# Tile 1 of a two-sided feature network in one transfer and three pieces, in place of two transfers and four pieces

## The chip, the cores and the metric

One core of one Trainium2 chip. The metric is the device time of one execution in microseconds. The engines are TensorE (PE in the profile; its weight loads are PEld), VectorE (DVE), ScalarE (ACT), GpSimd (POOL) and SyncE (SP), which issues most transfers. A transfer is split by rows over the core's 16 DMA engines and counts as landed when all sixteen have reported.

## What is computed

```python
B, IN, H = 512, 5120, 256
wh = jnp.clip(white_features @ W_ft.T, 0.0, 1.0)     # 512x5120 @ 5120x256
bh = jnp.clip(black_features @ W_ft.T, 0.0, 1.0)
x = jnp.concatenate([wh, bh], axis=1)
x = jax.nn.relu(x @ W1.T + b1)                       # 512 -> 32
x = jax.nn.relu(x @ W2.T + b2)                       # 32 -> 32
evaluation = x @ W3.T + b3                           # 32 -> 1
return evaluation * side_to_move[:, None]
```

All in float32. Nearly all work is in the first two products.

## The kernel before

The host lays `W_ft.T`, white and black beside each other as `packed`, 5120 rows of 1280 columns (256 of weights, 512 of white, 512 of black). The contraction runs over the rows, in 40 tiles of 128 rows; tile t is 640 KB. For each tile TensorE multiplies in three parts: a float32 number is split in a rounded `high` (fp32r) and the rest, `low`, and high x high, high x low and low x high are summed in PSUM (banks `acc`, one for each side and half of the weights). That is 12 matmuls of 512 columns for a tile (`tile`, `tile_in_pieces`, both through `product`, L481).

- SP loads `raw`, a ring of 12 tiles (`RAW_RING`). The first `EARLY` tiles come in two transfers each (L231), split as `ARRIVALS` says; the other tiles of the first 12 in one each (L233); tile 12 and later reuse a slot (L241) once DVE has made the low part of the tile that lay there.
- ACT rounds: `high` from `raw` by an activation (`split_high`, L284).
- DVE subtracts: `low` = `raw` - `high` (`split_low`, L330). `high` and `low` are rings of 8 tiles (`RING`), and ACT waits on `tile_used` before it writes into a slot again.
- The first `FINE` = 4 tiles go in pieces, so that PE can begin on part of a tile. Of these DVE also rounds the weights itself (L377) as soon as they land, beside ACT. `PIECES` holds the pieces of each tile. For the first `EARLY` tiles they are the weights, the two halves of white, and black; for the rest of the four the weights, white and black. `COMES_IN` says which of a tile's two transfers brings which piece. `tile_in_pieces` takes the features piece by piece in that order: high x high once the piece is rounded, low x high once the weights' low part is there, high x low once the piece's own low part is.
- From tile 8 on, pairs of tiles marked S in `PAIRS` are multiplied by seven block products instead of eight (`seven`, L522 to L524): DVE makes sums of blocks (`make_sums`, L340 to L357), ACT rounds them (L310), and DVE makes their low part, `sums_low` (L399). In the pairs marked D, POOL's queue brings the low part's features by an accumulating transfer (L268).
- The last pair is multiplied bank by bank (`grouped`, L576), then clipped, and the three small layers follow.

The lines that set the pieces and transfers of the first tiles:

```python
EARLY = 2
PIECES = [[W_COLS, slice(H, H + BATCH // 2), slice(H + BATCH // 2, H + BATCH), BLACK]] * EARLY \
    + [[W_COLS, WHITE, BLACK]] * (FINE - EARLY) + [[WHOLE]] * (RING - FINE)

ARRIVALS = [[slice(0, H + BATCH // 2), slice(H + BATCH // 2, ROW)]] * EARLY
COMES_IN = [[0, 0, 1, 1]] * EARLY
```

Before, tiles 0 and 1 thus come as 256 KB (weights and the first half of white, packets of 2,048 bytes) and 384 KB (the other half and black, packets of 3,072 bytes).

Of the kernel before, what the change touches and what calls it, by code (L numbers as in the profile page):

```python
# [54 lines left out]

SINGLES = slice(P, H + BATCH)
FINE = 4
EARLY = 2
PIECES = [[W_COLS, slice(H, H + BATCH // 2), slice(H + BATCH // 2, H + BATCH), BLACK]] * EARLY \
    + [[W_COLS, WHITE, BLACK]] * (FINE - EARLY) + [[WHOLE]] * (RING - FINE)  # L60

ARRIVALS = [[slice(0, H + BATCH // 2), slice(H + BATCH // 2, ROW)]] * EARLY
COMES_IN = [[0, 0, 1, 1]] * EARLY
PARAMS_AT_ONCE = 4
# [595 lines left out]
```

## Time and profile before

| | |
|---|---|
| Time, median of 3 runs | 115.04 us (114.75 to 115.22) |
| The profiled execution's own time | 115.1 us |
| Its span, first to last instruction | 113.3 us |
| TensorE busy | 110.0 us, 97% |
| VectorE busy | 103.0 us, 91% |
| ScalarE busy | 76.3 us, 67% |
| Moved by DMA | 31.63 MB, mean 279 GB/s |

A timeline row gives the start in microseconds from the span's start, the time to the group's end, the engine, the line, the operation, what it writes and reads, the shape and the count; in square brackets the idle time of the engine before it and what ended it. Ends of matmuls are modelled, so that they overlap; what counts is the distance of their starts. A DVE or ACT instruction's time overlaps a little with the next one's in the same way. In a row by windows the engines' busy time comes first, then the granted TensorE clock as a share of full speed, the mean busy share of the 16 DMA engines (it can read above 1) and GB/s.

### The profile page before, as it was taken

Reading aid. Unit: us, or ns where it says so; the run is one execution under the profiler, and the core shown is the slowest. Engines: PE = TensorE matmul, PEld = TensorE weight load, DVE = VectorE, ACT = ScalarE, POOL = GpSimd, SP = SyncE. Lnnn points to the kernel's source line nnn. Section 1 sums busy time; section 2 is a strip of 40 time slices with the busy share of each in tenths; the row PEclk is TensorE's granted clock in tenths of the full one; section 3 lists DMA queues with packets and bytes.
Section 4 is the critical chain, followed back from the end, with each engine's and each line's share of the span. In section 5 each row is a group of like instructions: output and inputs, shape, how many; then the busy total and the mean of one; then the engine's idle time right before and its main releaser. Section 6 shows DMA issues by size and latency. Waiting matters only on the chain.

```text
span 113.3 us, 1440 instructions
## 1 busy us (share of the span) xinstructions
PE 110.0 (97%) x519; PEld 88.8 (78%) x519; DVE 103.0 (91%) x137; ACT 76.3 (67%) x76; POOL 19.9 (18%) x34
## 2 busy tenths in 40 slices
PE   5999999999999999999999999999999999999992
PEld 2688888888888888888888888778888888777870
DVE  0569799999999999999999999999999999979862
ACT  4436787589889954999905999999905999400000
POOL 2000000000006800037200038238100033000600
PEclk9999999999999999999999999999999999999999
DMA  3999999999999999999999999999997009900000
GB/s 81 300 375 423 425 418 419 407 416 414 412 418 414 368 280 291 346 412 411 280 289 309 414 425 405 285 287 310 325 267 149 18 3 159 201 7 6 0 0 1
DMA packets 8014, 31.63 MB, mean 279 GB/s; under 512 B 1328, under 2 KB 1336, under 8 KB 8008
## 3 DMA queue, kind: packets, MB, share of 16 engines
q1 hardware_dynamic: 6056, 26.22, 58.3%
q0 software_dynamic: 1952, 5.33, 24.3%
q8 instruction: 4, 0.07, 0.2%
q14 instruction: 2, 0.02, 0.0%
HBM read 31.54 MB, written 0.00 MB: 278 GB/s over the span
## 4 chain that ended last, share of the span: by engine, by line
PE 97%; DVE 1%; issue 0%
PE acc L481 49%; PE p L522 7%; PE p L524 7%; PE p L523 7%; PE acc L523 5%; PE acc L524 5%; PE acc L522 5%; PE acc L576 4%; PE acc L477 2%; PE p L475 1%; PE p L576 1%; PE p L589 1%; PE p L622 0%; PE p L596 0%; PE p L627 0%
## 5 line engine op out<-in xcount | busy, mean ns | idle before, releaser
L284 ACT ACTIVATE high<-raw 128x1280 fp32r<-128x1280 f32 (+3 forms) x46 | 44.6, 1001 | 8.1 <-DMA raw<-packed 7.8
L330 DVE TENSOR_TENSOR low<-raw,high 128x1280 fp32r<-128x1280 f32 (+3 forms) x36 | 32.9, 949 | 2.6 <-ACT high L284 2.0
L310 ACT ACTIVATE sums_high<-sums 128x1280 fp32r<-128x1280 f32 x18 | 22.4, 1269 | 12.3 <-DVE sums L357 11.1
L399 DVE TENSOR_TENSOR sums_low<-sums,sums_high 128x1280 fp32r<-128x1280 f32 x18 | 26.0, 1482 | 0.0
L481 PE MATMUL acc<-high 128*128 128x512 f32 (+1 forms) x84 | 25.5, 385 | 0.0
L481 PE MATMUL acc<-high,low 128*128 128x512 f32 (+1 forms) x84 | 25.2, 382 | 0.0
L481 PE MATMUL acc<-low,high 128*128 128x512 f32 (+1 forms) x84 | 25.1, 380 | 0.0
L268 POOL DMA_DIRECT2D low<-packed x10 | 9.1, 907 | 76.2 <-ACT low L299 76.2
L481 PEld LDWEIGHTS acc<-high 128*128 128x128 f32 x84 | 15.6, 191 | 3.7 <-DVE high L377 0.7
L481 PEld LDWEIGHTS acc<-high,low 128*128 128x128 f32 x84 | 15.7, 191 | 3.0
L481 PEld LDWEIGHTS acc<-low,high 128*128 128x128 f32 x84 | 15.7, 191 | 3.0
L349 DVE TENSOR_TENSOR sums<-raw 128x1024 f32<-128x1024 f32 x9 | 11.0, 1220 | 0.1
L522 PE MATMUL p<-sums_high 128*128 128x512 f32 x27 | 10.8, 399 | 0.0
L299 ACT ACTIVATE low<-raw 128x1024 fp32r<-128x1024 f32 x10 | 10.5, 1046 | 0.3 <-DMA raw<-packed 0.3
L524 PE MATMUL p<-sums_high,sums_low 128*128 128x512 f32 x27 | 10.5, 390 | 0.0
L523 PE MATMUL p<-sums_low,sums_high 128*128 128x512 f32 x27 | 10.5, 390 | 0.0
L340 DVE TENSOR_TENSOR sums<-raw,sums 128x512 f32<-128x512 f32 (+1 forms) x18 | 8.0, 483 | 0.0
L340 DVE TENSOR_TENSOR sums<-sums,raw 128x512 f32<-128x512 f32 (+1 forms) x18 | 8.0, 483 | 0.0
L522 PEld LDWEIGHTS p<-sums_high 128*128 128x128 f32 x27 | 5.1, 188 | 1.9 <-DVE sums_low L399 1.0
L524 PEld LDWEIGHTS p<-sums_high,sums_low 128*128 128x128 f32 x27 | 5.1, 188 | 1.1
L523 PEld LDWEIGHTS p<-sums_low,sums_high 128*128 128x128 f32 x27 | 5.1, 188 | 0.9
L409 DVE TENSOR_TENSOR low<-raw,high 128x2560 fp32r<-128x2560 f32 x2 | 5.6, 2820 | 0.0
(83 smaller groups left out, 122.5 us busy)
## 6 DMA issues: line engine op xcount, KB each, us to landing
raw<-packed SPq DMA_DIRECT2D x38, 640.0 KB, 17.1
low<-packed POOLq DMA_DIRECT2D x10, 512.0 KB, 10.2
raw<-packed SPq DMA_DIRECT2D x2, 384.0 KB, 4.6
raw<-packed SPq DMA_DIRECT2D x2, 256.0 KB, 3.5
w_sb<-w1t POOLq DMA_DIRECT2D x1, 64.0 KB, 11.4
w_diag<-w2t POOLq DMA_DIRECT2D x4, 4.0 KB, 10.4
w_diag<-w3t POOLq DMA_DIRECT2D x4, 0.1 KB, 10.3
b_col<-b POOLq DMA_DIRECT2D x4, 0.1 KB, 10.3
```

The costliest lines, as they stand in the source:

```text
L268: gpsimd.dma_start(low[:, t % RING, BOTH], packed_v[:, t, BOTH], accum_op=ALU.add).then_inc(raw_added[t % RING], 16)
L284: nc.scalar.activation(high[:, t % RING, cols], raw[:, t % RAW_RING, cols], ACT.Copy).then_inc(high_ready, 1)
L299: nc.scalar.activation(low[:, t % RING, BOTH], raw[:, t % RAW_RING, BOTH], ACT.Copy, scale=-1.0).then_inc(negated, 1)
L310: nc.scalar.activation(sums_high[:, b, cols], sums[:, cols], ACT.Copy).then_inc(sums_high_ready, 1)
L330: nc.vector.tensor_tensor(low[:, s, cols], raw[:, t % RAW_RING, cols], high[:, s, cols].bitcast(f32), ALU.subtract).then_inc(low_ready, 1)
L340: nc.vector.tensor_tensor(dst, in0, in1, op).then_inc(sum_made, 1)
L349: nc.vector.tensor_tensor(t13, raw[:, u:u + 2, BLACK], raw[:, u, BOTH].rearrange("p (i n) -> p i n", i=2), ALU.subtract).then_inc(sum_made, 1)
L399: nc.vector.tensor_tensor(sums_low[:, b, cols], sums[:, cols], sums_high[:, b, cols].bitcast(f32), ALU.subtract).then_inc(sums_low_ready, 1)
L481: return nc.tensor.matmul(acc[side * HB + hb][:, cols], w[:, s, hb * P:(hb + 1) * P], x[:, s, start + cols.start:start + cols.stop], start ...
L522: nc.tensor.matmul(to[:, :], w_high, x_high, start=first, stop=False)
L523: nc.tensor.matmul(to[:, :], w_high, x_low, start=False, stop=False)
L524: return nc.tensor.matmul(to[:, :], w_low, x_high, start=False, stop=stop)
```

## The change

`EARLY` is 1 instead of 2. Everything else follows from it: `ARRIVALS` and `COMES_IN` hold tile 0 alone, tile 1 is loaded by L233 as one transfer of 640 KB in packets of 5,120 bytes, and `PIECES` gives tile 1 the three pieces of tiles 2 and 3.

```diff
--- before.py
+++ after.py
@@ -55,7 +55,7 @@
 
 SINGLES = slice(P, H + BATCH)
 FINE = 4
-EARLY = 2
+EARLY = 1
 PIECES = [[W_COLS, slice(H, H + BATCH // 2), slice(H + BATCH // 2, H + BATCH), BLACK]] * EARLY \
     + [[W_COLS, WHITE, BLACK]] * (FINE - EARLY) + [[WHOLE]] * (RING - FINE)
 
```

ACT's order at the start, before; `piece_loaded0_0` and `piece_loaded0_1` stand for the two transfers of tile 0, `piece_loaded1_0` and `piece_loaded1_1` for those of tile 1, `raw_loaded2` for tile 2's only one:

```order
L284 ACTIVATE high<-raw 128x256 [waits piece_loaded0_1]
L284 ACTIVATE high<-raw 128x512 [waits piece_loaded0_1]
L284 ACTIVATE high<-raw 128x256 [waits piece_loaded1_0]
L284 ACTIVATE high<-raw 128x256 [waits piece_loaded1_1]
L284 ACTIVATE high<-raw 128x512 [waits piece_loaded1_1]
L284 ACTIVATE high<-raw 128x512 [waits raw_loaded2] x2
```

and in the changed kernel:

```order
L284 ACTIVATE high<-raw 128x256 [waits piece_loaded0_0]
L284 ACTIVATE high<-raw 128x256 [waits piece_loaded0_1]
L284 ACTIVATE high<-raw 128x512 [waits piece_loaded0_1]
L284 ACTIVATE high<-raw 128x512 [waits raw_loaded1] x2
L284 ACTIVATE high<-raw 128x512 [waits raw_loaded2] x2
```

Tile 1's three activations, one of which needed only the first transfer, are two, and both need the whole tile.

TensorE, the white of tile 1 before, from its first matmul on:

```order
L481 MATMUL acc<-high 128x256 [waits high_ready,weights_rounded]
L481 MATMUL acc<-high 128x256
L481 MATMUL acc<-high,low 128x256 [waits low_ready]
L481 MATMUL acc<-high,low 128x256
L481 MATMUL acc<-low,high 128x256 [waits low_ready]
L481 MATMUL acc<-low,high 128x256
L481 MATMUL acc<-high 128x256 [waits high_ready]
L481 MATMUL acc<-high 128x256
L481 MATMUL acc<-high,low 128x256 x2
L481 MATMUL acc<-low,high 128x256 [waits low_ready]
L481 MATMUL acc<-low,high 128x256
```

and in the changed kernel:

```order
L481 MATMUL acc<-high 128x512 [waits high_ready,weights_rounded]
L481 MATMUL acc<-high 128x512
L481 MATMUL acc<-high,low 128x512 [waits low_ready]
L481 MATMUL acc<-high,low 128x512
L481 MATMUL acc<-low,high 128x512 [waits low_ready]
L481 MATMUL acc<-low,high 128x512
```

Twelve matmuls of 256 columns became six of 512; what they wait for has the same names, but is now filled from one landing. DVE's order changes in the same way (tile 1's two subtractions of 256 columns of white become one of 512, and its cast waits for `raw_loaded1`), SP issues one transfer fewer, and POOL's order is the same.

## Rows read from the trace of the kernel before

**Rows 1.** The page: TensorE's busy time, and the chain that ended last by engine.
```profile
PE 110.0 (97%) x519; PEld 88.8 (78%) x519; DVE 103.0 (91%) x137; ACT 76.3 (67%) x76; POOL 19.9 (18%) x34
...
PE 97%; DVE 1%; issue 0%
```

**Rows 2.** Busy time by stretches, 20 to 40 us.
```profile
20.00:40.00 20.00, 20.00 (x90) 16.55 (x89) 20.00 (x22) 17.74 (x17) 4.23 (x6) 1.00 1.02 404
```

**Rows 3.** Who waited for whom: total us, times, longest.
```profile
PEld p L522 <- DVE sums_low L399: 1.0, 4, 0.3
```

**Rows 4.** Timeline of TensorE, start to tile 2's first matmul.
```profile
1.19 1.46 PE L475 MATMUL p<-zeros 128*128 128x512 bf16 x3 [1.19 <-DVE zeros L371]
2.44 1.91 PE L477 MATMUL acc<-zeros 128*128 128x512 bf16 x4
...
7.58 0.40 PE L481 MATMUL acc<-high 128*128 128x256 f32 x2
...
8.34 0.51 PE L481 MATMUL acc<-high 128*128 128x256 f32 x2
8.69 0.40 PE L481 MATMUL acc<-high,low 128*128 128x256 f32 x2
...
10.55 0.39 PE L481 MATMUL acc<-high 128*128 128x512 f32 x1
```

**Rows 5.** Timeline of TensorE, first matmuls of tiles 4 and 5.
```profile
15.99 0.62 PE L481 MATMUL acc<-high 128*128 128x512 f32 x2
...
18.71 0.62 PE L481 MATMUL acc<-high 128*128 128x512 f32 x2
```

**Rows 6.** Timeline of ScalarE: first activation after each landing, tiles 1, 2, 4.
```profile
5.88 0.42 ACT L284 ACTIVATE high<-raw 128x256 fp32r<-128x256 f32 x1 [0.26 <-DMA raw<-packed]
7.87 0.94 ACT L284 ACTIVATE high<-raw 128x256 fp32r<-128x256 f32 x2 [1.58 <-DMA raw<-packed]
9.41 1.16 ACT L284 ACTIVATE high<-raw 128x512 fp32r<-128x512 f32 x2 [0.60 <-DMA raw<-packed]
10.97 1.15 ACT L284 ACTIVATE high<-raw 128x512 fp32r<-128x512 f32 x2 [0.41 <-DMA raw<-packed]
12.56 1.28 ACT L284 ACTIVATE high<-raw 128x1280 fp32r<-128x1280 f32 x1 [0.43 <-DMA raw<-packed]
```

**Rows 7.** Timeline of VectorE: tiles 2 and 3 begin, and tile 4.
```profile
9.45 0.28 DVE L377 CAST high<-raw 128x256 fp32r<-128x256 f32 x1
...
11.32 0.28 DVE L377 CAST high<-raw 128x256 fp32r<-128x256 f32 x1
...
13.87 6.24 DVE L330 TENSOR_TENSOR low<-raw,high 128x1280 fp32r<-128x1280 f32 x4 [0.60 <-ACT high L284]
```

**Rows 8.** Busy time by stretches; the last two columns are DMA share and GB/s.
```profile
3.00:3.50 0.50, 0.50 (x3) 0.17 (x2) 0.00 (x0) 0.00 (x0) 0.00 (x0) 1.00 1.07 418
...
4.50:6.50 2.00, 2.00 (x14) 1.96 (x14) 1.49 (x4) 1.35 (x3) 0.00 (x0) 1.00 0.95 240
...
12.00:18.00 6.00, 6.00 (x28) 4.98 (x27) 5.22 (x6) 4.66 (x5) 0.00 (x0) 1.00 1.02 420
```

**Rows 9.** Groups of ScalarE by shape, 3 to 14 us: busy us, mean ns.
```profile
L284 ACT ACTIVATE high<-raw 128x512 fp32r<-128x512 f32 x6 | 3.5, 621 | 1.0 <-DMA raw<-packed 1.0
L284 ACT ACTIVATE high<-raw 128x256 fp32r<-128x256 f32 x4 | 1.7, 417 | 4.1 <-DMA raw<-packed 4.1
```

**Rows 10.** Timeline of TensorE around its two waits for sums_low.
```profile
72.43 0.39 PE L522 MATMUL p<-high 128*128 128x512 f32 x1
...
77.36 0.62 PE L481 MATMUL acc<-high 128*128 128x512 f32 x2
...
97.76 0.39 PE L522 MATMUL p<-high 128*128 128x512 f32 x1
...
102.52 0.39 PE L524 MATMUL acc<-high,sums_low 128*128 128x512 f32 x1
```

**Rows 11.** Timelines: ScalarE rounds tiles 24 and 25; TensorE leaves tile 17.
```profile
54.84 1.88 ACT L284 ACTIVATE high<-raw 128x640 fp32r<-128x640 f32 x2
...
52.71 0.39 PE L522 MATMUL p<-high 128*128 128x512 f32 x1
```

## The prediction

> **What bounds the kernel now.** I read the page first. TensorE (PE) is busy for 97% of the span and the chain that ended last runs through it for 97% [rows 1], so a microsecond lost on PE early is lost at the end, unless PE waits for somebody later anyway. Then the table by stretches: from 20 us on VectorE (DVE) is busy without a gap as well [rows 2], and PE's weight loads have waited for DVE's `sums_low` four times [rows 3]. So there are two nearly equal chains, PE's and DVE's, and the question is how much lateness of PE the places hold at which PE waits for DVE.
>
> The change touches tile 1, so next comes PE's timeline there [rows 4]. PE turns from tile 0 to tile 1 at 7.58, and to tile 2 at 10.55. In between it waits once, at 8.34, for the second piece of white. From tile 4 on a tile takes 2.72 us, 12 matmuls at 0.227 [rows 5].
>
> ScalarE's (ACT's) timeline shows when data land, as ACT stands idle until each landing [rows 6]: the first 256 KB of tile 1 at 5.88, the other 384 KB at 7.87, tile 2 at 9.41, tile 4 at 12.56. The first of these is what lets PE go from tile 0 into tile 1 without a pause. DVE takes 1.87 us for a tile in pieces (9.45 to 11.32), and has a gap before tile 4: it would be free at 11.32 + 1.87 = 13.19 but begins at 13.87, after ACT's rounding [rows 7].
>
> **The change, part by part.**
>
> *One transfer for two.* Queued bytes stay the same. Busy share and rate of two stretches give the price of the shorter packets: with packets of 2,048 and 3,072 bytes 418 GB/s at a share of 1.07, so 391 GB/s for an engine that is busy; with 5,120 bytes 420 at 1.02, so 412 [rows 8]. 655,360 bytes take 1.68 us at the one and 1.59 at the other: 0.08 us saved (estimate). Bounds: 0 (the rates as printed hardly differ) and 0.08. I take 0.08. All of tile 1 is then there at 7.87 - 0.08 = 7.79, and tiles 2 and later land 0.08 earlier. But the weights and the first white piece, there at 5.88 before, come only now, 1.9 us later. That is the cost of the change.
>
> *Rounding.* ACT rounds white in one piece of 512 columns, 0.62 us, instead of two of 256, 0.42 each [rows 9]. Before, PE began 0.47 after ACT did (7.87 to 8.34), which is 0.42 and 0.05 for the semaphore. Now it is 0.62 + 0.05 = 0.67: PE can begin tile 1 at 7.79 + 0.67 = 8.46. The Trainium skill (Perfetto Trace Analysis, Optimizing Scalar/DVE Operations) says that an unsaturated ScalarE or VectorE that makes another engine idle may finish sooner with its instructions broken up, which speaks against this part; the trace agrees, as the shorter first piece would let PE begin 0.20 earlier. DVE's cast of the weights (0.3 us) begins with the same landing and is done before ACT.
>
> *PE.* It is free at 7.58 and begins at 8.46: 0.88 idle. The old wait at 8.34 goes (8.46 is later than it). A restart costs something too: the two 256-column matmuls from 8.34 to 8.69 took 0.35 where half of 0.227 each makes 0.23, so 0.11 to 0.12. Tile 1 has twelve whole matmuls: 2.72 + 0.11 = 2.83, and tile 2 begins at 8.46 + 2.83 = 11.29, against 10.55. PE is **0.74 late** from there. The low parts follow on DVE within its 1.87 us for a tile, from 7.8 to 9.7, in the order in which PE asks for them; the last, black's, PE needs only for its eleventh matmul, at 8.46 + 0.11 + 10 x 0.227 = 10.8.
>
> *DVE.* Its whole tile 1 now runs from 7.8 to about 9.7, so tile 2 starts there and not at 9.45, tile 3 at 11.5, and DVE is free at 13.4. Tile 4's rounding is there at 13.87 - 0.08 = 13.79. The gap covers it; if it did not, DVE's unbroken row up to 101 us would shift by what sticks out.
>
> *What of the 0.74 survives.* Two places show PE waiting on DVE [rows 10]. From 72.43 to 77.36 are 21 matmuls, 4.76 us at 0.227; they took 4.93, so 0.17 idle. From 97.76 to 102.52 are 20, 4.53; they took 4.76, so 0.23. DVE's side does not move by PE's lateness, so a late PE walks through both without stopping: **0.40 taken back**. Bounds: 0, if DVE moved with PE, and 1.0, all that rows 3 show. ACT, which waits until PE has used a slot, has room: its pair at 54.84 needs tile 17, which PE had left by 52.71 [rows 11], over 2 us before.
>
> *The queues.* SP issues one transfer fewer at the start, so the following ones are asked for sooner; they wait in the queues anyway. The reload of slot 1 waits for DVE's last part of tile 1, some 0.3 us later; the transfers already queued cover that. POOL's row is unchanged.
>
> Sum: 0.74 - 0.40 = **+0.34 us**. The profiled execution took 115.1 (span 113.3), so 115.44 (span 113.6). The median of the runs is 115.04, 0.06 lower; against it the sum gives **115.4 us**. About 0.5%, or 0.58 us, is what a measurement can tell from no change: my forecast lies inside that, on the slow side.
>
> **The rivals.**
>
> 1. *The early hold-up goes away with the small pieces.* Between 4.5 and 6.5 the queues moved 240 GB/s instead of 420 [rows 8], 0.86 us of transfer lost, just while tile 1's pieces were due. If that came of the pieces, tile 1 would land at 6.93 and be rounded at 7.60, so that PE would not wait at all. PE gains the old stall (0.05 + 0.11 = 0.16), and DVE, fed earlier, gives up the 0.40 too: -0.56, 114.5 us. Half of the effect gives about 115.0. For it: tile 0's pieces passed at full rate just before, so the loss needs a cause in tile 1. Against: PE's products, ACT's and DVE's first work fall in that stretch too, so that the cause may lie in the time and not in the pieces; then one transfer suffers as two did. Chance 0.20. The Trainium skill (DMA: Bandwidth & Descriptors, Anatomy of one DMA) prices a transfer at 2.0 us fixed plus its bytes at 436 GB/s; if that fixed part came off the queue with the second transfer, tile 1 would be there by 5.9 and the time would be this rival's. The trace speaks against it: 640 KB land every 1.55 to 1.6 us [rows 6], all of which is transfer.
>
> 2. *The slowest of the sixteen DMA engines decides, and now it holds all of tile 1* (slower). A transfer counts as landed when its last engine is done. The last 384 KB came 1.99 us after the first 256 KB, where 412 GB/s makes 0.95: 1.04 lost. Before, only the second half of the tile waited for that; now its start does, and any further hold-up moves PE one for one. From a landing 0.24 later than forecast (8.03) the result is over 0.5% slower. One more such hold-up: +0.34 + 1.04, 116.4 us. Chance 0.18.
>
> 3. *PE's clock falls in the pause* (slower). The zero matmuls at the start ran 0.42 apart [rows 4], 1.2 GHz, against 0.227 later. Should 0.88 us idle bring that back for tile 1, it costs 12 x 0.2 = 2.4 us: 117.8. The granted clock is 1.00 in every stretch I looked at, but no stretch after the start has such a pause. Chance 0.03.
>
> 4. *DVE is the real bound and hides all.* If the weight loads' whole 1.0 us of waiting is slack, 0.74 disappears and 0.08 of earlier landing is gained: 115.0. But the matmuls' own distances show only 0.40. Chance 0.09.
>
> The change does do what it says: the order of SP's issues shows it, so I give no chance to its being void.
>
> **The numbers.** Forecast 0.50, rivals 0.20, 0.18, 0.03, 0.09. Faster by over 0.5%: the best part of rival 1, 0.07. Slower by over 0.5%: 0.17 of rival 2, rival 3, and 0.05 of the forecast whose landing comes a little late or whose 0.40 is not all taken back: 0.25. Within: 0.68. The range goes from 114.7 (rival 1 not quite whole) to 116.1 (rival 2 with two thirds of a hold-up, and the bound of nothing taken back, 115.8).
>
> **What would show it.** ACT's first activation on tile 1 at about 7.8, PE's first matmul of it at about 8.5, tile 2's first at 11.3; steps of 0.227 through 72 to 78 and 97 to 103 us with no stop at `sums_low`; DVE's first 1,280-column subtraction at 13.8; the last chain on PE again. A landing before 7.0 makes rival 1, one after 8.0 rival 2, matmuls 0.43 apart after the pause rival 3. If the stops at 73.8 and 99.2 are still there, the part on what survives is wrong.

## The result and the profile after

| | before | changed |
|---|---|---|
| Median of 8 runs each, us | 114.97 (114.65 to 115.31) | 116.11 (115.29 to 118.51) |
| Ratio, 95% interval | | 1.0096 (1.0058 to 1.0133) |
| Profiled execution, us (span) | 115.10 (113.3) | 116.23 (114.4) |

The changed kernel is slower by about 1.0%, some 1.1 us. Every ratio here leaves out executions more than 1.5% above the fastest of their kernel, for the changed kernel the one of 118.51 us, whose mean granted clock was 0.985; the experiments come back to it.

The page of the changed kernel, first part and chain:

```profile
PE 109.4 (96%) x513; PEld 88.4 (77%) x513; DVE 102.8 (90%) x136; ACT 75.8 (66%) x75; POOL 20.0 (17%) x34
...
PE 90%; DMA 6%; SPq 1%; ACT 1%; DVE 1%; issue 0%
```

Against [rows 1] the chain has a new link: before PE's first product on tile 1 it now runs over a DMA (6%), not over PE, so that the landing of tile 1 now sets when PE goes on. ScalarE's timeline, which shows the landings of tiles 1, 2 and 4, as [rows 6] did:

```profile
8.50 1.15 ACT L284 ACTIVATE high<-raw 128x512 fp32r<-128x512 f32 x2 [3.02 <-DMA raw<-packed]
10.09 1.15 ACT L284 ACTIVATE high<-raw 128x512 fp32r<-128x512 f32 x2 [0.44 <-DMA raw<-packed]
...
13.21 1.28 ACT L284 ACTIVATE high<-raw 128x1280 fp32r<-128x1280 f32 x1 [0.42 <-DMA raw<-packed]
```

Tile 1 is there at 8.50 instead of 7.87, tile 2 at 10.09 instead of 9.41, tile 4 at 13.21 instead of 12.56: everything is 0.63 to 0.68 late. The forecast had it 0.08 early. TensorE's timeline from the end of tile 0 to tile 2's first matmul, beside [rows 4]:

```profile
6.89 0.62 PE L481 MATMUL acc<-low,high 128*128 128x512 f32 x2
9.27 0.70 PE L481 MATMUL acc<-high 128*128 128x512 f32 x2 [1.77 <-ACT high L284]
9.81 0.62 PE L481 MATMUL acc<-high,low 128*128 128x512 f32 x2
...
12.11 0.62 PE L481 MATMUL acc<-high 128*128 128x512 f32 x2
```

PE begins tile 1 at 9.27 and tile 2 at 12.11, 1.56 us later than before. VectorE's timeline, beside [rows 7]:

```profile
8.50 0.30 DVE L377 CAST high<-raw 128x256 fp32r<-128x256 f32 x1 [2.30 <-DMA raw<-packed]
...
12.24 0.29 DVE L377 CAST high<-raw 128x256 fp32r<-128x256 f32 x1
...
14.53 6.24 DVE L330 TENSOR_TENSOR low<-raw,high 128x1280 fp32r<-128x1280 f32 x4 [0.34 <-ACT high L284]
```

DVE begins tile 4 at 14.53 instead of 13.87: its chain is 0.66 late too. And the two stretches of [rows 10] in TensorE's timeline of the changed kernel:

```profile
73.99 0.39 PE L522 MATMUL p<-high 128*128 128x512 f32 x1
...
78.75 0.62 PE L481 MATMUL acc<-high 128*128 128x512 f32 x2
...
99.15 0.39 PE L522 MATMUL p<-high 128*128 128x512 f32 x1
...
103.68 0.39 PE L524 MATMUL acc<-high,sums_low 128*128 128x512 f32 x1
```

21 matmuls in 4.76 us and 20 in 4.53: both stops for `sums_low` are gone. PE was 1.56 late at tile 2 and the profiled execution is 1.13 longer, so 0.43 was taken back; the prediction said 0.40.

**Where the landing went.** The trace has the moment at which each of the 16 DMA engines reported its share of a transfer. For the last part of tile 1, sorted, read from the trace's semaphore events (us):

```
before         5.88 5.88 6.49 6.54 6.70 6.70 6.71 6.81 6.83 6.91 7.10 7.13 7.20 7.31 7.46 7.85
changed        5.77 5.80 5.81 5.82 5.87 5.91 5.93 5.97 5.98 5.98 6.09 7.12 7.33 7.75 8.42 8.48
tile 1 alone   5.59 5.59 5.67 5.74 5.76 5.79 5.80 5.81 5.83 5.84 5.86 5.95 6.00 7.32 7.42 7.42
```

(The third line is of experiment 8. The events do not name their engine.) Each line is one execution. With whole rows eleven engines are through by 6.1, earlier than before, and five are late by 1 to 2.4 us. The transfer has landed when the last is through. The bytes moved are the same. By stretches (last two columns: DMA share, GB/s), before and then changed:

```profile
4.00:8.00 4.00, 4.00 (x23) 3.60 (x23) 2.79 (x7) 1.51 (x5) 0.00 (x0) 1.00 0.98 318
```

```profile
4.00:8.00 4.00, 3.50 (x19) 2.74 (x18) 1.84 (x4) 0.98 (x3) 0.00 (x0) 1.00 0.92 317
```

The early hold-up takes as much from the queues in both. Before, it was spread over the engines; in the changed kernel's execution a few of them bear it, and all of tile 1 waits for those.

### The profile page after: what moved, and what is told of

It is laid out like the page before. It is cut to its first block, busy times and chain, and to the rows that moved or that the text cites. A ratio compares the mean times of both kernels' runs of the same rounds, so it can differ in the third digit from the quotient of the medians.

```text
span 114.4 us, 1425 instructions
## 1 busy us (share of the span) xinstructions
PE 109.4 (96%) x513; PEld 88.4 (77%) x513; DVE 102.8 (90%) x136; ACT 75.8 (66%) x75; POOL 20.0 (17%) x34
## 4 chain that ended last, share of the span: by engine, by line
PE 90%; DMA 6%; SPq 1%; ACT 1%; DVE 1%; issue 0%
PE acc L481 45%; PE p L523 7%; PE p L524 7%; PE p L522 7%; DMA raw<-packed 6%; PE acc L523 5%; PE acc L524 5%; PE acc L522 5%; PE acc L576 4%; PE p L576 1%; PE p L589 1%; SPq L231 1%; ACT high L284 1%; PE p L622 0%; PE p L596 0%
```

## The experiments

**1. Are the transfers or the pieces the loss?** First the old two transfers with the new three pieces:

```diff
-COMES_IN = [[0, 0, 1, 1]] * EARLY
+COMES_IN = [[0, 0, 1, 1], [0, 1, 1]]
```

(with `EARLY` 2 and `PIECES` as in the changed kernel).

> The old two transfers of tile 1, the new three pieces. Both halves of the change act through the same landing: white of 512 columns straddles the two transfers. Theory A (the late landing of one whole transfer is the loss): tile 1 is complete at 7.9 us as before, PE begins it at 7.87 + 0.67 = 8.5 and tile 2 at 11.4, 0.85 late, of which 0.40 is taken back at the two waits for sums_low: +0.45 us against before, about half of what the full change costs. Rival B (the coarser pieces are the loss, transfers do not matter): the same +1.0 to 1.1 us as the full change.

Measured: ratio 1.0040 (1.0021 to 1.0059), +0.46 us. Tile 1's rounding of white and PE's first matmul of it in the profiled execution, ScalarE's timeline and then TensorE's:

```profile
7.41 1.15 ACT L284 ACTIVATE high<-raw 128x512 fp32r<-128x512 f32 x2 [1.46 <-DMA raw<-packed]
```

```profile
8.18 0.70 PE L481 MATMUL acc<-high 128*128 128x512 f32 x2
```

The median is what theory A expected, and not rival B's 1.0 us or more: waiting for both transfers costs 0.46, as the prediction's sum gives it for a landing near 7.8. The profiled execution was an early one. Its tile 1 landed at 7.41, and at 115.14 us it was only 0.04 above the profiled execution of before. The rest of the change's 1.1 us is in the single transfer.

The counterpart is one transfer and the old four pieces (`PIECES` with `* 2` and `FINE - 2`, otherwise as changed):

> One transfer for tile 1, the old four pieces. Theory A: the landing of the single transfer is late (8.0 to 8.5 us); PE begins 0.2 us earlier than in the full change, because ACT's first piece is 0.42 instead of 0.62: +0.8 to 0.9 us against before. Rival B (pieces): no loss, +0.0 to 0.1 us.

Measured: 1.0059 (1.0029 to 1.0088) over seven of 12 executions. All twelve lie between 114.57 and 118.14, with a median of 116.16. Without the two whose mean clock was 0.985 the median of the other ten is 115.95, 1.1 us over before, so the ratio makes this kernel look better than it is. Rival B is refuted either way. Tile 1 landed at 8.08 in the profiled execution, and PE began 0.56 after it instead of 0.77: the finer first piece lets PE begin 0.2 earlier after a landing, as expected. The times scatter too much to show that 0.2, and it does not cure the landing.

**2. How much lateness of PE is hidden?** The kernel before, with PE alone held:

```diff
-                pe.wait_ge(weights_rounded, s + 1)
+                pe.wait_ge(weights_rounded, s + 1 + (s == 1))
```

> The kernel before, PE alone held at tile 1 until tile 2's weights are rounded (9.75 us). ACT, DVE and the transfers are as before. PE begins tile 1 at 9.8 instead of 7.58: 2.2 late, with 0.11 for the restart and 0.16 of the old stop gone 2.17 at tile 2. If late work is taken back by 0.40 at the two waits for sums_low and no more: +1.75 us. If DVE were the real bound and hid more (rival 4 of the prediction): +1.2 or less. If the pause lets the clock fall (rival 3): half clock after the pause, +2.4 us more, at 4.1 in all, and matmuls 0.43 apart.

Measured: 1.0168 (1.0147 to 1.0190), +1.9 us; profiled 116.70. PE began tile 4 at 18.02, 2.03 after [rows 5]; 1.60 of it reached the end, so 0.43 was taken back again. DVE began tile 4 no later than before (13.70 against 13.87). Rival 4 of the prediction, which hides all of 0.74, is refuted. The granted clock stayed at 1.00 over PE's pause of 1.81 us.

**3. Do the issues hold up the DMA engines?** SP's issues are slow just then (one took 1.39 us in the changed kernel's trace). The changed kernel, paced:

```diff
             for s in range(len(ARRIVALS), RAW_RING):
+                if s == 4:
+                    sync.wait_ge(piece_loaded[0][1], 16)
```

> The changed kernel, SP waits for tile 0's second landing (4.5 us) before it issues tile 4 and the following; tiles 1 to 3 are already queued, 4.7 us of transfer. Theory I (the hold-up of some DMA engines between 4 and 8 us comes of the issues going on meanwhile, which themselves take 0.5 to 1.4 us instead of 0.43 there): tile 1 lands by 7.0, PE begins at 7.7, and the time falls to 115.0 or below, no slower than before. Theory T (the hold-up lies in the time or in the reads themselves, long issues are its effect): landing at 7.8 to 8.5 as in the changed kernel, and +0.9 to 1.1 us.

Measured: 1.0106 (1.0077 to 1.0136); tile 1 landed at 8.89, so theory I's landing by 7.0 did not come. The run does not refute the theory, though. SP issued nothing from 3.0 to 4.5 us, but the other eight issues then went out from 4.55 on, one of them taking 1.32 us, and so in the very stretch of the hold-up. Experiment 8 is the one without issues there. The profiled execution happened to show something else. TensorE's timeline of the paced kernel (its two added lines move the line numbers by two):

```profile
6.77 0.63 PE L483 MATMUL acc<-low,high 128*128 128x512 f32 x2
9.66 0.70 PE L483 MATMUL acc<-high 128*128 128x512 f32 x2 [2.26 <-ACT high L286]
...
11.46 1.05 PE L483 MATMUL acc<-high 128*128 128x512 f32 x2
12.31 1.05 PE L483 MATMUL acc<-high,low 128*128 128x512 f32 x2
...
14.55 0.62 PE L483 MATMUL acc<-high,low 128*128 128x512 f32 x2
15.00 0.62 PE L483 MATMUL acc<-low,high 128*128 128x512 f32 x2
```

and its stretches (third column from the right: granted clock):

```profile
10.80:14.10 3.30, 3.30 (x10) 2.52 (x9) 3.23 (x9) 2.46 (x5) 0.00 (x0) 0.50 1.02 425
14.20:16.00 1.80, 1.80 (x10) 1.48 (x9) 1.47 (x2) 1.50 (x2) 0.00 (x0) 1.00 1.01 421
```

After the pause of 2.26 us PE runs for about 1 us, and then the granted clock is 0.50, 1.2 GHz, from 10.7 to 14.1 us. Pairs start 0.85 apart instead of 0.45; from 10.67 to 14.55 five pairs took 3.88 us where 2.27 is usual, so the clock cost 1.6. This execution took 118.23, the others of the same kernel 115.6 to 116.6. That is rival 3 of the prediction, in some executions.

**4. Whole rows or number of transfers?** Tile 1 comes in two transfers of 64 whole rows, and everything waits for both (the waits for tile 1 count 16 further, which is not shown):

```diff
-                sync.dma_start(raw[:, s, :], packed_v[:, s, :]).then_inc(raw_loaded[s], 16)
+                for rows in ((slice(0, P // 2), slice(P // 2, P)) if s == 1 else (slice(0, P),)):
+                    sync.dma_start(raw[rows, s, :], packed_v[rows, s, :]).then_inc(raw_loaded[s], 16)
```

> The changed kernel, but tile 1 comes as two transfers of 64 rows each, in packets of 5,120 bytes; everything of tile 1 waits for both. It tells the number of transfers from the length of packets and the order of bytes. Theory P (the tail of tile 1 comes with whole rows of 5,120 bytes, packets that one held-up DMA engine has to finish): the landing is as in the changed kernel, 8.1 to 8.9 us, and the time +0.8 to +1.2 us. Rival N (one transfer for two is what matters): it lands at 7.4 to 7.9 as before, PE begins at 8.1 to 8.6, +0.4 to +0.5 us like the kernel with the old transfers and three pieces.

Measured: 1.0084 (1.0069 to 1.0100). ScalarE's timeline has the landing:

```profile
8.28 1.15 ACT L285 ACTIVATE high<-raw 128x512 fp32r<-128x512 f32 x2 [2.65 <-DMA raw<-packed]
```

The landing and the time are theory P's, not rival N's: two transfers do not help if their packets are whole rows. What theory P says of the engines is not in this trace. Fifteen of the 32 reports came by 6.2, the other 17 from 6.7 to 8.3, and those of tile 2 lie within 0.7 us, against 2.4 in the changed kernel; the queues moved 259 GB/s from 4 to 8 us, not 317. Here it was no small group of engines that fell behind, and yet tile 1 was late.

**5. Weights and white first, coarse pieces.** Tile 1 is cut behind white:

```diff
-ARRIVALS = [[slice(0, H + BATCH // 2), slice(H + BATCH // 2, ROW)]] * EARLY
-COMES_IN = [[0, 0, 1, 1]] * EARLY
+ARRIVALS = [[slice(0, H + BATCH // 2), slice(H + BATCH // 2, ROW)], [slice(0, H + BATCH), BLACK]]
+COMES_IN = [[0, 0, 1, 1], [0, 0, 1]]
```

> Two transfers for tile 1, cut behind white (768 and 512 columns), and the new three pieces. Theory A (what costs is that PE's first piece waits for the whole tile): weights and white are there by 6.3 to 6.9, PE begins by 7.0 to 7.6, and nothing is lost: -0.1 to +0.2 us, even with the coarser pieces. Rival B (coarser pieces cost by themselves): +0.3 us or more although PE does not wait for a landing.

Measured: 0.9974 (0.9953 to 0.9995), -0.3 us: no loss, and a little better than theory A's bound of -0.1. In the profiled execution weights and white were there at 5.91, earlier than the 6.3 to 6.9 expected. TensorE's timeline:

```profile
6.97 0.62 PE L481 MATMUL acc<-low,high 128*128 128x512 f32 x2
7.43 0.62 PE L481 MATMUL acc<-high 128*128 128x512 f32 x2
```

PE goes from tile 0 into tile 1 with no pause, on white in one piece of 512 columns. The coarse pieces cost nothing once the landing is early enough.

**6. Is the fallen clock the pause's doing?** The kernel before, PE held until tile 3's weights (`s + 1 + 2 * (s == 1)` in experiment 2's line):

> The kernel before, PE alone held at tile 1 until tile 3's weights are rounded (11.6 us): it stands idle from 7.3 to 11.6 instead of to 9.6. Clock theory (a long enough pause lets the clock fall to 1.2 GHz; the paced kernel's profiled run fell after 2.4 us idle, the held one did not after 2.0): granted clock 0.5 in a stretch after the pause, matmuls 0.427 apart there, 15 or so of them, so 3 us more than the plain lateness of 4.0 + 0.1 - 0.16 - 0.40 = 3.5: +5 to +6.5 us. Rival (the clock falls for another reason, an accident of the run): clock 1.0 throughout, +3.5 us.

Measured: 1.0332 (1.0286 to 1.0378), but the executions fall into two groups. Three of six had a mean clock of 0.995 to 0.997 and took 118.23 to 118.53 (+3.4); three had 0.981 to 0.986 and took 119.98 to 120.13, 1.6 more. (A mean of 0.995 to 0.998 also stands beside many executions of the kernel before; in the changed kernel's trace it is a granted clock of 0.50 from 114.0 us on, in the last half microsecond.) The profiled execution is of the first group: PE paused for 3.31 us and the clock stayed at 1.00. So with the same hold on PE the clock fell in half of the executions, as far as their mean clocks tell, and cost 1.6 us where 3 had been expected. Taken over all kernels here, seven executions have a mean clock of 0.981 to 0.986: one of eight of the changed kernel, two of twelve with one transfer and the old pieces, one of six paced, and these three. PE pauses in all four kernels. Of the 61 executions of the kernel before that ran beside the experiments none has one, and none of the 34 of the three kernels of experiments 5 and 7, in which PE goes into tile 1 with no pause. The five other kernels, in which PE stops for a shorter or a longer time, have none in 32.

The reverse is the changed kernel with four zero matmuls in the pause:

```diff
             for s in range(FINE):
+                for _ in range(4 if s == 1 else 0):
+                    nc.tensor.matmul(p7[:, :], zeros[:, 0:P], zeros[:, :], start=True, stop=True)
                 tile_in_pieces(s)
```

> The changed kernel with four zero matmuls on PE between tiles 0 and 1 (0.9 us, which ends before tile 1 is rounded). Clock theory: the far runs near 118 us, with a mean clock of 0.985, come of the pause; filled, none of 6 to 12 runs is above 117, and the median is as the changed kernel's, +0.8 to +1.2 us. Rival: far runs stay, one in about six.

Measured: 1.0098 (1.0082 to 1.0115), 115.86 to 116.51, no mean clock below 1.0 in six. In the profiled execution 0.23 us of the pause were left. This fits the clock theory, but with far executions in one of eight or so, none in six is weak evidence by itself. It shows well that the median loss is not the clock's: it is the same with the pause mostly filled and the clock at 1.0.

**7. Cutting more.** Tile 2 is cut like tile 1 of experiment 5 (a third entry in both lists):

> The version with tile 1 in 768 and 512 columns, and tile 2 cut the same way. The runs so far give the time as the larger of PE's start on tile 4 plus 98.7 and DVE's start on tile 4 plus 101.2. Theory L (whole rows of 5,120 bytes are held up wherever they come first): cutting tile 2 too moves tile 3's and 4's landings earlier or leaves them; DVE begins tile 4 at 13.2 to 13.5 and the time is -0.3 to -0.6 us against before. Theory T (the hold-ups end by about 8 us, whatever is on the queues): tile 2 lands as in that version plus 0.08 for the shorter packets, DVE begins tile 4 at 13.5 to 13.7, -0.1 to -0.3 us.

Measured: 0.9982 (0.9967 to 0.9998); DVE began tile 4 at 13.39. DVE's start is as theory L says, the time (-0.2 us) as theory T says, and nothing is gained over experiment 5: it does not tell them apart. Then tile 1 in three transfers:

```diff
-ARRIVALS = [[slice(0, H + BATCH // 2), slice(H + BATCH // 2, ROW)]] * EARLY
-COMES_IN = [[0, 0, 1, 1]] * EARLY
+ARRIVALS = [[slice(0, H + BATCH // 2), slice(H + BATCH // 2, ROW)], [W_COLS, WHITE, BLACK]]
+COMES_IN = [[0, 0, 1, 1], [0, 1, 2]]
```

> Tile 1 in three transfers (weights, white, black: packets of 1,024, 2,048 and 2,048 bytes), three pieces, each used as it lands. Theory L (shorter packets are held up less): black lands by 7.4, weights and white by 5.9, and the time is -0.3 to -0.5 us. Theory S (two transfers are enough; a third only adds an issue of 0.47 us and shorter packets): as with 768 and 512 columns, -0.3 to 0.0 us.

Measured: 0.9971 (0.9950 to 0.9993), median 114.58, the lowest of all kernels here, but not told apart from experiment 5. ScalarE's timeline:

```profile
6.03 1.40 ACT L284 ACTIVATE high<-raw 128x512 fp32r<-128x512 f32 x2 [0.34 <-DMA raw<-packed]
8.68 1.16 ACT L284 ACTIVATE high<-raw 128x512 fp32r<-128x512 f32 x2 [1.25 <-DMA raw<-packed]
```

In its profiled execution white is there at 6.03 and black by 6.8, as theory L had it, and all of tile 2 at 8.68, earlier than in any other. The time, -0.3 us, fits theory L and theory S alike.

**8. Tile 1 alone on the queues.** The changed kernel, SP waiting for tile 1 before it issues tile 2:

```diff
             for s in range(len(ARRIVALS), RAW_RING):
+                if s == 2:
+                    sync.wait_ge(raw_loaded[1], 16)
```

> The changed kernel, SP issues tile 2 and the following only when tile 1 has landed. It leaves the queues empty for some 2 us and delays everything after, so only tile 1's landing counts. Theory C (the late DMA engines are held up because the others already draw tiles 2 to 4 beside them, or because issues go on): tile 1, alone on the queues, lands at 6.0 to 6.6. Theory R (the hold-up lies in tile 1's own reads or in the time): 7.5 to 8.9 as before. In both cases the time is far later: DVE's chain begins at the landings of tiles 2 to 4, 2 to 3 us late, +1.5 to +3.5 us.

Measured: 1.0197 (1.0175 to 1.0220). Tile 1 landed at 7.42, between the two theories' bounds and nearer to R. Once tile 0 was there no other transfer ran beside it, SP issued nothing from 2.1 to 7.4 us, and three engines were still 1.3 us behind the other thirteen (third line of the landings above). So the hold-up is there without neighbours and without issues; the 8.1 to 8.9 of the five profiled executions with whole rows and full queues leave up to 1.5 us that may come of neighbours or issues, which this run does not tell apart. Tile 2, issued at 7.44, was reported by all engines within 0.7 us: a whole-row transfer that runs later has no such tail here.

**Two chains, one rule.** From two profiled executions I take two constants. The held kernel of experiment 2, where PE never stops later, gives time = PE's start on tile 4 + 98.69 (116.70 - 18.015). The kernel before gives time = DVE's start on tile 4 + 101.23. The larger of the two sums should be the time of all others:

| kernel | PE on tile 4 | DVE on tile 4 | rule, us | measured, us |
|---|---|---|---|---|
| changed | 17.55 | 14.53 | 116.24 (PE) | 116.23 |
| old transfers, new pieces | 16.46 | 13.46 | 115.15 (PE) | 115.14 |
| one transfer, old pieces | 17.11 | 14.08 | 115.80 (PE) | 115.81 |
| two by rows | 17.30 | 14.07 | 115.99 (PE) | 116.00 |
| held longer | 19.84 | 13.68 | 118.53 (PE) | 118.53 |
| filled pause | 17.18 | 14.16 | 115.87 (PE) | 115.86 |
| paced (clock fell) | 19.54 | 14.91 | 118.23 (PE) | 118.23 |
| cut behind white | 15.59 | 13.52 | 114.75 (DVE) | 114.75 |
| tile 2 cut too | 15.72 | 13.39 | 114.62 (DVE) | 114.64 |
| three transfers | 15.59 | 13.14 | 114.37 (DVE) | 114.36 |
| tile 1 alone | 17.56 | 15.99 | 117.22 (DVE) | 117.35 |

All but the last agree within 0.02 us. Before, DVE's chain led by 115.10 - (15.99 + 98.69) = 0.42, and that is the slack which a late PE uses up.

## Why the prediction missed its forecast, point by point

- **One transfer for two, "0.08 us saved", a landing at 7.79: wrong, and it is the step that failed.** It landed at 8.50. The price of packets while the queues run full was right to use after 8 us (landings 1.55 to 1.59 apart), but the start is not such a stretch. The prediction saw the hold-up there ([rows 8], 240 GB/s), and carried it over as if its effect on the landing depended on bytes alone. In the changed kernel it depended on which engines bore it, since the last one decides. This was rival 2, with a chance of 0.18. It was right in its mechanism and place, and took place in part (landing 0.71 after the forecast, not 1.04).
- **Rounding, 0.67 from ACT's start to PE's: 0.77 measured** (8.50 to 9.27). The activation took 0.63 as said; 0.14 passed to PE's first matmul, not 0.05. The first kernel of experiment 1 has 0.77 as well. The prediction took its 0.05 from a stop of a moment, and after these longer pauses it was 0.14. The Trainium skill (Perfetto Trace Analysis, Optimizing Scalar/DVE Operations) says that breaking up the instructions of an unsaturated ScalarE may let work finish sooner where they make another engine idle. The trace agrees where PE waited (it began 0.2 us sooner after the landing, the second kernel of experiment 1); where PE did not wait, coarse pieces cost nothing (experiment 5).
- **Restart and tile 1, 2.83: right**, 2.84.
- **PE 0.74 late: 1.56.** The difference, 0.82, is 0.71 of landing, 0.10 of the start and 0.01 of the rest.
- **0.40 taken back: right**, 0.43, in the changed kernel and in the held one.
- **DVE unmoved: wrong with the landing.** It was 0.66 late. As PE was later still, it did not show; had PE not waited at all, DVE alone would have made 14.53 + 101.23 = 115.76, +0.66 us. The rivals priced a late landing by PE only.
- **The sum, with measured terms:** 1.56 - 0.43 = +1.13, and 115.10 + 1.13 = 116.23, the profiled time. The forecast's +0.34 falls outside the interval of +0.67 to +1.53 us. The forecast lay inside what a measurement can tell from no change, and the prediction gave a slowdown of over 0.5% a chance of 0.25.
- **The range, 114.7 to 116.1, held by luck.** The median, 116.11, lies at its very edge. Its upper end was worked out from two thirds of rival 2's hold-up; a landing a tenth of a microsecond later, and landings scatter by more than that between executions, would have been outside.
- **Rival 1** (hold-up goes with the small pieces) is refuted by the landing: tile 1 was not at 5.9 or 6.93 but at 8.50. The Trainium skill (DMA: Bandwidth & Descriptors, Anatomy of one DMA) gives the fixed 2.0 us for a transfer that GpSimd issues, whereas SP issues these; in this trace no such part comes off a full queue when two transfers are merged.
- **Rival 3** (clock) was given 0.03. It happens in some executions, in one of the eight of the changed kernel by its mean clock. Where the price can be read it is 1.6 us (experiments 3 and 6), not 2.4, as the clock was back after eight matmuls or so and not after twelve. The changed kernel's own far execution lay 2.4 over its median and was not traced, so how much of that is the clock stays open. The 1.00 that the windows print for the first 4 us is no reading: the trace's record of the clock begins at 5.34 us before and at 4.77 in the changed kernel.
- **Rival 4** is refuted by experiment 2.

What stays open is the cause of the hold-up. Single packets take far longer in it than later: before, five of 3,072 bytes that began between 4.5 and 5.2 us took 0.67 to 1.16 us each, where 0.12 is the median, and in the changed kernel the two longest of 5,120 bytes took 0.67 and 0.86, where it is 0.20. Issues and neighbours are at most part of the cause (experiment 8). Across the profiled executions with full queues whole rows landed at 8.1 to 8.9, and tile 1 cut by columns at 6.8 to 7.9, and the times follow. That column cuts help is shown; their mechanism is not, as length of packets and order of bytes change together, and experiment 4 shows a late landing without a small group of late engines.

## What to carry to other kernels

This kernel's critical transfer lies in the first microseconds, where the queues did not run evenly. For such a one, take the landing from the slowest DMA engine of a like transfer, not from bytes over the full rate, and cut it so that what the engine needs first has a transfer of its own. Where two engines are both busy throughout, find for each the constant between a start early on and the end; their difference is the slack, and each later question is then a maximum of two sums.

## What the runs showed of the hardware

- Between 4 and 8 us some DMA engines fell behind the others. In the changed kernel eleven had reported tile 1 by 6.1 us and the other five came 1.0 to 2.4 us later; with tile 1 alone on the queues three came 1.3 us later than the thirteenth. In the changed kernel the gap then stayed (2.4 us between the first and the last report of tile 2, 2.2 for tile 4) and landings came 1.55 to 1.59 us apart; with tile 1 in two transfers of whole rows it was 0.7 at tile 2.
- The granted clock fell to 0.50 from 10.7 to 14.1 us in the paced kernel, after a pause of PE of 2.26 us, and stayed at 1.00 after pauses of 1.77, 1.81 and 3.31 us in other profiled executions. By their mean clocks it fell in three of six executions of the kernel held longer, which took 1.6 us more than the other three.
